# A quantised feed-forward behind a token mixer: where its first scale is found, how its second pass begins, and which engine clears and rounds when

## What was changed

The chain that finds the first scale stands at the end of the first program, with the rounding of chunk 0 of `x2t` (now VectorE's), the scale of the gate and up products and a first silu. In the first pass GpSimd rounds chunk c + 2 after its product of tile 1, and clears the 64 unused rows of `hid` chunk by chunk, after its product of tile 3, where it cleared all of them at the start. TensorE does 27 products that nobody reads around the second scale's chain. The second pass rounds, clamps and multiplies chunk 0 tile by tile (tile 0 rounded by VectorE) and chunk 1 in halves; ScalarE rounds chunk c + 3 after it scales chunk c, where it rounded chunk c + 2 before it.

```diff
 # first program, at the end of each engine's stream
+    # TensorE
+    nc.tensor.transpose(osum[0:1, 0, 0:P], top[:, 0:1], ident[:])
+    mm(osum[:, 1, 0:1], row[:], lead[:, 0:1])
+    # ScalarE
+    nc.scalar.activation(first[:], magic[:], ACT.Silu)
+    # VectorE
+    nc.vector.tensor_reduce(top[:, 0:1], amx[:], AX.X, ALU.max)
+    nc.vector.tensor_reduce(lead[:, 0:1], osum[0:1, 0, 0:P], AX.X, ALU.max)
+    nc.vector.tensor_scalar(scl[:, 0:1], osum[:, 1, 0:1], sig[:, 0:1], 1.0 / QMAX, ALU.mult, ALU.mult)
+    nc.vector.reciprocal(inv[:, 0:1], scl[:, 0:1])
+    nc.vector.tensor_scalar(x2t[:, :, 0:CH], x2t[:, :, 0:CH], inv[:, 0:1], MAGIC, ALU.mult, ALU.add)
+    nc.vector.tensor_scalar(sga[:], sgu[:], scl[:, 0:1], None, ALU.mult)
 # second program, GpSimd
-    nc.gpsimd.memset(hid[ROWS[-1]:P, NI - 1, :], 0.0)
+    nc.gpsimd.memset(hid[ROWS[-1]:P, NI - 1, cols(0)], 0.0)
     for c in range(NC):
-        if 0 < c < NC - 1:
-            magic_of(c + 1)
         for t in range(1, NI, 2):
             ...
             nc.gpsimd.tensor_tensor(hid[0:r, t, cols(c)], ups[0:r, t // 2, :], sil[0:r, t % 3, :], ALU.mult)
+            if c < NC - 1 and t == 3:
+                made(pool, c, 3)
+                nc.gpsimd.memset(hid[ROWS[-1]:P, NI - 1, cols(c + 1)], 0.0)
+            if c < NC - 2 and t == 1:
+                round_x(c + 2)
 # second program, ScalarE
-    hid_magic(hid[:, 0:NI // 2, cols(0)], F["hid_halved"])
-    hid_magic(hid[:, NI // 2:NI, cols(0)], F["hid_magic"])
-    hid_magic(hid[:, :, cols(1)], F["hid_magic"])
+    for t in range(1, NI):
+        hid_magic(hid[:, t, cols(0)], F["tile_magic"])
+    for a in HALVES:
+        hid_magic(hid[:, a:a + NI // 2, cols(1)], F["tile_magic"])
+    hid_magic(hid[:, :, cols(2)], F["rest_magic"])
     for c in range(NC):
-        if c + 2 < NC:
-            hid_magic(hid[:, :, cols(c + 2)], F["hid_magic"])
         scale_down(c)
+        if c + 3 < NC:
+            hid_magic(hid[:, :, cols(c + 3)], F["rest_magic"])
 # second program, VectorE
+    def clamped(v, h, n):
+        nc.vector.tensor_scalar(h, v, MAGIC - QMAX - 1.0, MAGIC, ALU.max, ALU.subtract)
+        ve.wait_ge(F["tile_floor"], n)
+        nc.vector.tensor_scalar(h, h, QMAX, None, ALU.min).then_inc(F["tile_ready"], 1)
+    for t in range(NI):
+        hid_tile(t)     # t = 0: tensor_scalar by inv and MAGIC; others wait for tile_magic; then clamped
-    hid_quantise(0)
-    hid_quantise(1)
+    for n in range(len(HALVES)):
+        hid_half(n)     # waits for tile_magic, then clamped
 # second program, TensorE
+    def warm(n):
+        for _ in range(n):
+            nc.tensor.matmul(gup[:, 0, 0, :], wgt[:, 0, 0:P], xq[:, 0, cols(0)], start=True, stop=True)
+    warm(18)            # after tile 5's products of the last chunk
     nc.tensor.transpose(turned, top[:, 1:2], ident[:])
+    warm(3)
     nc.tensor.matmul(spread, row[:], lead[:, 1:2], start=True, stop=True)
+    warm(6)
-    down(0)
+    down_tiles(0)       # waits for each tile, two products for each
+    down_tiles(1)       # waits for each half
+    turn_down(0)
-    for c in range(1, NC):
+    for c in range(2, NC):
         down(c)
         turn_down(c - 1)
```

More of the change, by code:

```diff
@@ L29 @@
 NI = (I + P - 1) // P
+HALVES = (0, NI // 2)
 ROWS = [min(P, I - P * t) for t in range(NI)]
@@ L227, in build @@
         sig = kept("sig", [P, 2])
+        top = kept("top", [P, 2])
+        lead = kept("lead", [1, 2])
+        row = kept("row", [1, P])
+        scl = kept("scl", [P, 2])
+        inv = kept("inv", [P, 2])
+        magic = kept("magic", [P, 1])
+        sga = kept("sga", [P, 2, NI])
+        first = kept("first_silu", [P, 1])
         W = {n: sem(n + "_weights_loaded") for n in "mixer bias out_b out_w norm wo qkv clip".split()}
@@ L241, in build @@
         s_passed = sem("passed")
+        F = {n: sem("ffn_" + n) for n in """constants inverse_ready top_ready top_turned top_found top_spread scale_ready
+            x_magic x_floor xq_ready gate_done up_done silu_done ups_ready even_ready odd_ready hid_max chain
+            tile_magic tile_floor tile_ready rest_magic first_clamp hq_ready down_done scaled down_turned out_ready""".split()}
         def stand(eng):
@@ L1133, in _ @@
                     schedule(pe, head, tick, tail)
+                    pe.wait_ge(F["constants"], 2)
+                    pe.wait_ge(S["osum_read"], 2 * NB)
+                    pe.wait_ge(F["top_ready"], 1)
+                    nc.tensor.transpose(osum[0:1, 0, 0:P], top[:, 0:1], ident[:]).then_inc(F["top_turned"], 1)
+                    pe.wait_ge(F["top_found"], 1)
+                    mm(osum[:, 1, 0:1], row[:], lead[:, 0:1]).then_inc(F["top_spread"], 1)
                 @block.scalar
@@ L1451, in _ @@
                     schedule(act, head, tick, tail)
+                    act.wait_ge(F["constants"], 2)
+                    nc.scalar.activation(first[:], magic[:], ACT.Silu)
                 @block.vector
@@ L1866, in _ @@
                     schedule(ve, head, tick, tail, chain, 2 * NK + 3 + NG * 3)
+                    ve.wait_ge(S["amax_ready"], NB)
+                    nc.vector.tensor_reduce(top[:, 0:1], amx[:], AX.X, ALU.max).then_inc(F["top_ready"], 1)
+                    ve.wait_ge(F["top_turned"], 1)
+                    nc.vector.tensor_reduce(lead[:, 0:1], osum[0:1, 0, 0:P], AX.X, ALU.max).then_inc(F["top_found"], 1)
+                    ve.wait_ge(F["top_spread"], 1)
+                    nc.vector.tensor_scalar(scl[:, 0:1], osum[:, 1, 0:1], sig[:, 0:1], 1.0 / QMAX, ALU.mult, ALU.mult
+                                            ).then_inc(F["chain"], 1)
+                    ve.wait_ge(F["chain"], 1)
+                    nc.vector.reciprocal(inv[:, 0:1], scl[:, 0:1]).then_inc(F["inverse_ready"], 1)
+                    ve.wait_ge(F["inverse_ready"], 1)
+                    ve.wait_ge(S["x2T_copied"], CH // L)
+                    nc.vector.tensor_scalar(x2t[:, :, 0:CH], x2t[:, :, 0:CH], inv[:, 0:1], MAGIC, ALU.mult, ALU.add
+                                            ).then_inc(F["x_magic"], 1)
+                    nc.vector.tensor_scalar(sga[:], sgu[:], scl[:, 0:1], None, ALU.mult).then_inc(F["scale_ready"], 1)
                 @block.gpsimd
@@ L1881, in _ @@
                     nc.gpsimd.memset(magicp, MAGIC).then_inc(s_id, 1)
+                    nc.gpsimd.memset(magic[:], MAGIC).then_inc(F["constants"], 1)
+                    nc.gpsimd.memset(row[:], 1.0).then_inc(F["constants"], 1)
                     def power(dst, src, s):
@@ L2135, in build @@
             hmx = sb("hmx", [P, 2, NC])
[L2136 to L2142, removed]
             sda = sb("sda", [P, NK])
@@ L2156, in build @@
             orows = out.rearrange("(n p) e -> p n e", p=P)
-            F = {n: sem("ffn_" + n) for n in """constants inverse_ready top_ready top_turned top_found top_spread scale_ready
-                x_magic x_floor xq_ready gate_done up_done silu_done ups_ready even_ready odd_ready hid_max chain
-                hid_halved hid_magic first_clamp hq_ready down_done scaled down_turned out_ready""".split()}
             s_outp = [sem("out_written0"), sem("out_written1")]
@@ L2180, in _, with round_x @@
                 def _(pool):
[L2181 to L2186, removed]
+                    nc.gpsimd.memset(hid[ROWS[-1]:P, NI - 1, cols(0)], 0.0).then_inc(F["constants"], 1)
+                    def round_x(c):
                         v = x2t[:, :, cols(c)]
                         nc.gpsimd.tensor_scalar(v, v, inv[:, 0:1], MAGIC, ALU.mult, ALU.add).then_inc(F["x_magic"], 1)
+                    pool.wait_ge(F["x_magic"], 2)
                     pool.wait_ge(F["constants"], 3)
-                    pool.wait_ge(F["inverse_ready"], 1)
                     for c in range(NC):
-                        if 0 < c < NC - 1:
-                            magic_of(c + 1)
                         for t in range(1, NI, 2):
@@ L2199, in _ @@
                                                     sil[0:r, t % 3, :], ALU.mult).then_inc(F["odd_ready"], 1)
+                            if c < NC - 1 and t == 3:
+                                made(pool, c, 3)
+                                nc.gpsimd.memset(hid[ROWS[-1]:P, NI - 1, cols(c + 1)], 0.0).then_inc(F["constants"], 1)
+                                pool.wait_ge(F["constants"], 4 + c)
+                            if c < NC - 2 and t == 1:
+                                round_x(c + 2)
                 @block.scalar
                 def _(act):
-                    act.wait_ge(F["constants"], 2)
-                    nc.scalar.activation(ups[:, 0, 0:1], magic[:], ACT.Silu)
                     act.wait_ge(F["inverse_ready"], 1)
[L2206 to L2209, removed]
+                    v = x2t[:, :, cols(1)]
+                    nc.scalar.activation(v, v, ACT.Identity, bias=magic[:], scale=inv[:, 0:1]
+                                         ).then_inc(F["x_magic"], 1)
                     act.wait_ge(F["scale_ready"], 1)
@@ L2238, in _ @@
```

(78 more changed lines are left out.)

## What the kernel has to compute

```python
def _act_fake_quant(x, clip_factor):
    scale = sigmoid(clip_factor) * max(abs(x)) / 127
    return clip(round(x / scale), -128, 127) * scale
def _L0_ffn_ref(x, clip_x, clip_down, w_gate, w_up, w_down):
    xq = _act_fake_quant(x, clip_x[0])
    gate = einsum('bsh,ih->bsi', xq, _weight_fake_quant(w_gate))   # i = 704
    up = einsum('bsh,ih->bsi', xq, _weight_fake_quant(w_up))
    h = _act_fake_quant(silu(gate) * up, clip_down[0])
    return einsum('bsi,hi->bsh', h, _weight_fake_quant(w_down))
h = h + _L0_ffn_ref(_layernorm(h), ...)
```

## Baseline

| | us |
|---|---|
| median of 3 runs (lowest, highest) | 683.89 (682.65, 685.26) |
| the profiled execution, its span | 682.8, 681.0 |
| first gate product of the feed-forward starts | 571.91 |
| last product of the second pass's scale chain (`inv`) starts | 634.77 |
| first down product starts | 641.13 |
| down products of chunks 2, 3, 4 start | 650.38, 654.53, 658.47 |

### Its profile

The page is one execution under the profiler, slowest core; times in us unless marked ns, Lnnn a source line. Parts: engine busy times, 40 slices in busy tenths (PEclk is TensorE's granted clock), DMA queues, the critical chain, the costliest instruction groups (busy, mean ns, idle before and its releaser), DMA issues. The chain is left out here.

```text
span 681.0 us, 14226 instructions
## 1 busy us (share of the span) xinstructions
PE 601.2 (88%) x4490; PEld 368.4 (54%) x4490; DVE 538.4 (79%) x987; ACT 386.5 (57%) x729; POOL 447.5 (66%) x539
## 2 busy tenths in 40 slices
PE   5276889999999999999999999999988965888396
PEld 3153646566766666665767666666653632322143
DVE  2877587878879797888888797988876754899685
ACT  1541446555655656555656656565654645788593
POOL 6225377787887878796888878787876773676000
PEclk9669799999999999999999999999999995899599
DMA  8417255453726263444527162534347000000024
GB/s 237 124 37 180 94 94 145 105 147 72 176 61 171 79 139 124 93 149 99 153 64 185 54 162 88 128 124 93 116 72 188 2 1 0 2 0 1 0 93 155
DMA packets 95462, 68.23 MB, mean 100 GB/s; under 512 B 5056, under 2 KB 95168, under 8 KB 95424
## 3 DMA queue, kind: packets, MB, share of 16 engines
q1 hardware_dynamic: 95424, 67.75, 38.2%
HBM read 38.11 MB, written 29.36 MB: 99 GB/s over the span
## 5 line engine op out<-in xcount | busy, mean ns | idle before, releaser
L1529 DVE TENSOR_REDUCE nm<-rg 128x2 f32<-128x512 f32 x256 | 165.1, 684 | 20.2 <-PE rg L490 18.5
L1170 ACT ACTIVATE pr<-ex 128x512 f32<-128x512 f32 x256 | 138.4, 593 | 71.7 <-PE ex L490 69.2
L1926 POOL TENSOR_TENSOR pair<-pr 128x1024 f32<-128x1024 f32 x64 | 151.1, 2361 | 7.6 <-ACT pr L1170 7.5
L490 PE MATMUL rg<-kst,qst 96*128 96x256 bf16 x512 | 92.3, 278 | 8.9 <-DVE nm L1529 6.5
L490 PE MATMUL ex<-qst,kst 98*128 98x256 bf16 x512 | 78.6, 273 | 1.1 <-ACT pr L1170 0.6
L490 PE MATMUL osum<-pr,vs 128*32 128x256 f32 x1024 | 75.3, 388 | 1.6 <-DVE tt L1557 1.6
L490 PEld LDWEIGHTS rg<-kst,qst 96*128 96x128 bf16 x512 | 37.7, 98 | 63.0 <-DVE nm L1529 42.0
L490 PE MATMUL gen<-ewt,ekv 128*128 128x256 f32 x256 | 63.5, 393 | 0.1
L490 PEld LDWEIGHTS ex<-qst,kst 98*128 98x128 bf16 x512 | 45.0, 97 | 24.8 <-issue 11.1
L1569 DVE RECIPROCAL yw<-yw 128x256 f32<-128x256 f32 x32 | 56.1, 1753 | 1.1
L1951 POOL TENSOR_TENSOR spl<-rest,spl 128x512 bf16<-128x512 f32 x32 | 37.1, 1159 | 27.6 <-ACT spl L1233 27.2
(11 more groups left out here) (144 smaller groups left out, 1235.8 us busy)
## 6 DMA issues: line engine op xcount, KB each, us to landing
split_scratch<-spl SPq DMA_DIRECT2D x32, 384.0 KB, 2.9
qst<-split_scratch SPq DMA_DIRECT2D x32, 384.0 KB, 5.5
kst<-split_scratch SPq DMA_DIRECT2D x32, 384.0 KB, 6.9
split_scratch<-spl SPq DMA_DIRECT2D x32, 256.0 KB, 2.8
xts<-in_xt SPq DMA_DIRECT2D x16, 256.0 KB, 2.8
xns<-in_xn SPq DMA_DIRECT2D x16, 256.0 KB, 3.1
split_scratch<-spl SPq DMA_DIRECT2D x32, 128.0 KB, 2.0
out_h<-x2t SPq DMA_DIRECT2D x8, 512.0 KB, 2.9
```

The costliest lines, as they stand in the source:

```text
L490: return nc.tensor.matmul(o, a, b, start=start, stop=stop)
L1170: nc.scalar.activation(pr[:, u % 4, 2 * half:2 * half + 2, :], ex[:, half, :], ACT.Exp, scale=float(FH) ** -0.5).then_inc(S["exp_done"], 1)
L1529: nc.vector.tensor_reduce(nm[:, b[1] % 2, j // 4 % 2, c:c + 2], rg[:, n % 2, :].rearrange("p (s k) -> p s k", s=2), AX.X, ALU.max, negate= ...
L1926: nc.gpsimd.tensor_tensor(ps2[:, m % 2], pr[:, 2 * m % 4], pr[:, 2 * m % 4 + 1], ALU.add).then_inc(S["pair_ready"], 1)
```

## A guess before measuring

Three places bound differently: border waiting, VectorE in the first pass, ScalarE idling for TensorE between passes. Terms 1.5 - 1.0 + 3.0 = 3.5 us, weighed up to about 5: 678.9 us, 8 in 10 between 675.6 and 682.2.

## Measured

| | before | after |
|---|---|---|
| median, us | 683.89 | 680.68 |
| lowest, us | 681.36 | 677.35 |
| profiled execution, us | 682.8 | 678.1 |
| its span, us | 681.0 | 676.3 |

A forecast was written before the change was run, and what follows sets the result against it.

The forecast's parts named there:

- The size of the second pass's gain: Between the passes and into the second pass: 3 us gained, at most 2.68 us plus a tile's share.
- Its reason: Second pass's start: tile by tile the first products start about 5 us sooner and ScalarE's 2.68 us idle goes.
- the unread products keep the clock up: Between the passes: the unread products keep TensorE's clock up; no separate size was given.
- The border of the two programs: The first scale's chain runs before the border, the clearing is short, the blocked product costs little: 1.5 us gained.
- The first pass: VectorE bounds: about 2.5 us gained at the start, 3.5 us given back, so about 1 us lost.
- the hold-up: First pass: GpSimd's rounding, directly after its product, delays VectorE's second half of quantising some 0.7 us in five chunks.
- the weighing: Final step: the 3.5 us sum, plus up to 3.5 us if GpSimd's rounding doesn't hold VectorE up, taken as about 5 us.
- the class that had 0.25: Whole kernel: a time within 0.5% of before, chance 0.25; faster by over 0.5% had 0.70, slower 0.05.

## Looking back

### Why the prediction was near, and which steps failed

The main cause of the 3 us is the start of the second pass. In the kernel before, TensorE began the 24 products of its first two chunks 6.4 us after the second scale was known and did them in one row, in 8.39 us. The granted clock was 0.50 from 641 to 645 and 0.90 from 645 to 650. VectorE and ScalarE had work to do on chunks 2 and 0 and waited 2.73 and 2.68 us for TensorE. The row in the timeline of the kernel before:

```profile
641.13 8.39 PE L2377 MATMUL banks<-x2t,wdt 128*128 128x512 bf16 x24 [6.65 <-DVE x2t L2323]
```

After the change those products are spread over the time in which ScalarE rounds and VectorE clamps, and the stretch from the second scale's reciprocal to the last addition fell from 41.48 to 38.41 us. With the whole second pass put back alone, that stretch was 42.12 us and the time 682.39 us, a ratio of 0.9988 to the kernel before (0.9973 to 1.0003), where the full change has 0.9956 (0.9942 to 0.9969).

**The size of the second pass's gain** was forecast at 3 us, and the stretch gave 3.07. That it came so near is in part luck: the reason was only half right, and the same second pass took 0.84 us more when only GpSimd's rounding had been moved.

**Its reason was only half right.** The prediction put it on the first chunk's tiles (its hidden rows rounded, clamped and multiplied tile by tile), which let the first products start 5 us sooner and end ScalarE's idle time, and on products that nobody reads, which keep TensorE's clock up. The products did start sooner (1.5 us after the reciprocal, where it had been 6.4), and the idle time of 2.68 us went. But with chunk 0 still tile by tile and chunk 1 whole, 2.39 of the 3.07 us were gone and the time was 682.93 us. An estimate from the twelve products of chunk 1, which took 4.55 us behind 4.06 us of idle TensorE where twelve take 3.08 us in the steady part, puts 1.5 us of it on the fallen granted clock (0.87 from 642 to 646, 0.70 from 646 to 650). With chunk 0 in halves as well as chunk 1, 1.11 us were gone at a clock of 1.00, and the time was 681.12 us, which can't be told from 680.68. So the halves of chunk 1, to which the prediction gave no part of the gain, were worth most in these runs, and the two parts, each taken away alone, cost more together (3.5 us) than the whole gain.

**That the unread products keep the clock up** is true, but no run shows a gain from it: without them the granted clock was 0.50 where the down products begin, chunk 0's products took 4.86 us instead of 3.92, and the stretch was 38.42 us instead of 38.41. TensorE was waiting for VectorE there at either clock.

**The border of the two programs** was to give 1.5 us and gave 1.34, from the mixer's last maximum to VectorE's first even product of `hid`. The chain that finds the first scale ran before the border. The 12-element product that had taken 1.77 us, and had ended with GpSimd's clearing of 3.51 us (at 570.86 and 570.83), took 0.23 us.

**The first pass** was to win 2.5 us at its start and to give 3.5 back, 0.7 us in each of five chunks, because GpSimd's rounding would directly follow its product and hold up VectorE's second clamp. It won 2.88 us and gave back 2.55 us by the trace. The mechanism of the hold-up is the one that was forecast: the clamp went from 0.43 to 1.23 us and the period from 6.74 to 7.52 us; with the rounding moved behind GpSimd's product of tile 5 the clamp was back at 0.43 us, the period at 6.81 us, and the stretch from the mixer's last maximum to the second scale fell from 68.08 to 65.28 us. The sum was off, at minus 1.0 us where it came out at plus 0.4. The larger miss is that fewer chunks paid: in chunks 1 and 2 VectorE's second clamp had taken 1.37 and 1.38 us in the kernel before already. Chunk 2's period had been 7.31 us, so chunk 2 lost 0.21 us, and only chunks 3 to 5 lost the full 0.78 us. The Trainium skill's page "SBUF — State Buffer", section "Who interferes with whom", says that a VectorE instruction in a two-port mode and a GpSimd instruction exclude one another for their whole length. The trace agrees so far as its rough spans on GpSimd go: the clamp, 0.43 us alone, took 1.23 us and ended 0.3 us behind the rounding, which took 1.55 us where it takes 1.12 us alone.

**The steps that failed are the first pass's term and the last one, the weighing.** The terms (1.5 for the border, minus 1.0 for the first pass, 3.0 for the second) summed to 3.5 us, and this was raised to 5 for the chance that the hold-up would not come. It came, at 0.78 us in each of three chunks. The measured 3.0 us has an interval (2.1 to 4.0) that holds the 3.5 us and not the 5. But the 3.5 us is near in part by luck, since the first pass's term missed by 1.4 us and the terms as the two traces show them come to 4.8 us. Because of the weighing a gain of over 0.5% was called the likeliest, at 0.70, and 0.44% was measured, which lies in the class that had 0.25; the time of 680.68 us is inside the range, 675.6 to 682.2.

**What stays open:** the trace's stretches sum to 4.8 us gained, the medians to 3.2. Executions of the kernel after spread over 6 us, and the four slowest have the lowest mean clock (0.954, against 0.968 in the two fastest); the traced one, at 0.965, had a higher clock than 13 of the 19. With GpSimd's rounding moved behind its product of tile 5 and the second pass unchanged, the clock fell in that pass and cost 0.84 us. Whether such falls are the rest of the difference was not tried. Nor do the medians show the 2.80 us that the rounding's place costs: 679.55 us with it moved, against 680.68, with overlapping intervals. At like mean clocks the times hint at it: 678.3 to 680.2 us at 0.957 and 0.958 with it moved, 680.3 to 682.5 us at 0.959 and 0.960 in the kernel after. No run took away the border's change, the first pass's better start or ScalarE's new order alone, so their shares are read from the trace or not known.

### What to carry to other kernels

Where two engines can't run side by side, look at what an instruction comes to stand beside when it is moved, not only at whether its result is ready in time: a rounding that was ready early enough cost 0.8 us in each of three chunks, on the engine that bound the pass. Between two stages, find the engine that does its work in one row at the end of the gap, and give it parts of that work early; here the second chunk's halves were worth more than the first chunk's tiles (2.39 and 1.11 us of the stretch). Where work is added to hold a clock, time the kernel without it too: here the engine that the clock was held for was waiting anyway.

### What the runs showed of the hardware

- VectorE's first clamp from 32 to 16 bits took 0.42 us for one tile of 512 elements, 1.75 us for three tiles, and 1.76 us for six, with no GpSimd instruction beside it. The Trainium skill's page "VectorE: DVE Perf Modes", section "What auto-detection actually checks", says that the two-port mode for a single source wants the outermost dimensions of source and destination both even, or equal. The trace agrees so far as it goes: three strips of `hid`, written into one run of `hq`, took the time of twice as many elements in six strips. No run changed the layout alone, so the cause is not shown.
- Behind the same 2.38 us of idle TensorE, in the same code, the granted clock stayed at 1.00 in one execution and fell to 0.83 and 0.75 in two windows of 4 us, from 638 on, of another, where the idle time ended at 639.95.
- Two GpSimd instructions back to back (a product and a rounding) and two of VectorE's clamps ended in turn, at 603.40, 603.95, 604.93 and 605.21: the second clamp (0.43 us alone) ended 0.3 us behind the rounding that had started 0.6 us ahead of it.
